# Two coupled LSTM recurrences on one NeuronCore: one PSUM bank per stream and gate kind, gates and cells kept in PSUM

## The chip, the cores and the metric

The kernel runs on one NeuronCore of a Trainium2 chip, as one launch. The metric is the device time of an execution in microseconds (us). Five engines work side by side, each through its own queue in program order: TensorE (PE in the rows; PEld is its weight load), VectorE (DVE), ScalarE (ACT), GpSimd (POOL) and SyncE (SP). They meet through semaphores: an instruction raises one when it ends, another waits until it has reached a value. SBUF is the large on-chip memory. PSUM is the small one that TensorE writes into, eight banks of 2 KB per partition.

## The reference, cut to what matters

The model is a chain of token mixer, encoder/decoder LSTM, expert layer, graph attention and a top-k feed-forward over 4 sequences of 1101 tokens. Only the LSTM is touched. It has two encoder recurrences (one runs forward over the tokens, one backward), then a decoder recurrence that starts from their last states, with hidden size 128.

```python
def step(carry, xw):
    h, c = carry
    z = xw + h @ U
    i, f, g, o = jnp.split(z, 4, axis=-1)
    i = jax.nn.sigmoid(i)
    f = jax.nn.sigmoid(f)
    g = jnp.tanh(g)
    o = jax.nn.sigmoid(o)
    c = f * c + i * g
    h = o * jnp.tanh(c)
    return ((h, c), h)
...
h_fwd = _lstm(x @ Wf + bf, Uf, reverse=False)
h_bwd = _lstm(x @ Wb + bb, Ub, reverse=True)
latent = jnp.concatenate([h_fwd, h_bwd], axis=-1)
rep = jnp.broadcast_to(latent[:, None, :], (x.shape[0], x.shape[1], 2 * H))
dec = _lstm(rep @ Wd + bd, Ud, return_sequences=True)
return dec @ Wo + bo
```

So there are 1101 steps in which the two encoder streams go side by side, and after them 1101 steps of the decoder alone. Each step needs the h of the one before.

## The kernel before, in words

**State.** Class `ScanStream` holds one recurrence: `fwd`, `bwd` (both with `shared=True`) or `dec`. Hidden units lie on the 128 partitions, the 4 sequences on columns, so every vector operation of a step is 128x4, or 128x12 for a scan that carries a step of three columns per sequence. Sigmoids are made with tanh: gates come out as tanh of half their input, and the kernel adds 1 where it uses them.

**One step of a stream, on TensorE** (`pe_step`). The 16 products of U with h are added into PSUM: h is held as a high part `out_sub` and a low part `out_rest`, U in three parts. The forget gate's products go to bank `z_f`, those of the input, candidate and output gates to `z_ig` (in the decoder the output gate has `z_o`). `f_ready` is raised when the forget gate is complete, `ig_ready` or `o_ready` when the others are.

**On ScalarE** (`act_step`): tanh of `z_f` into `forget` (L497), tanh of two gates into `cell_by` (L500), tanh of the output gate into `out_by` (L505), and once the cell is there tanh of the cell into `out_by` (L508).

**On VectorE**: `dve_forget` (L513) makes (forget + 1) times `c_half` into `cell_add`; `dve_cell` (L519) is a scan over `cell_by` and `cell_add` that writes `cell`; `dve_out` (L526) makes `out_scaled`; `dve_half` (L534) makes `c_half` from `cell` for the next step; `dve_state` (L538) makes the high part of the new h and raises `hi_ready`, for which TensorE's next step waits; `dve_low` (L547) makes the low part.

**Where things lie before.** `forget`, `cell_by`, `cell_add`, `c_half` are in SBUF in all three streams. `cell` is in SBUF in the encoder and in a PSUM bank of its own in the decoder. `z_f` and `z_ig` have two banks each per stream, used in turn by groups of four steps.

**Seeds.** Before a step's products can be added, its bank columns must hold the part of z that does not depend on h. In the encoder `seed` writes it for four steps at once, by three products with the inputs (L787) and one with the bias (L789) for a gate. One gate is seeded after each step of a stream, into the bank that the stream is not using. In the decoder the seeds are products of `z_in` with an identity (L909).

**Order.** Everything is in the order written out by hand: `step` in `encoder` interleaves the two streams on each engine, `time_loop` unrolls `BODY` steps (32; 16 in the encoder as `ENC_BODY`) in a hardware loop and the rest after it. Inside a loop the values that semaphores are compared with are t+1, 2(t+1) and the like. They depend on the loop's counter, so they are computed into registers on each engine's queue: the built program has REGISTER_ALU and ISA rows for it. Where a register instruction stands right behind a `wait_ge`, the builder hangs the wait on the register instruction, and the compute instruction comes after it. The expert stage has that pattern already, in one of the two halves of its loop body. Here is VectorE's order there in the kernel before (`x_hid` is raised by TensorE; L1349 is the ReLU; the first half has the register instruction, the second has not).

```order
L1348 REGISTER_ALU [waits x_hid]
L1349 TENSOR_SCALAR hid<-exH 128x512 [waits x_res]
...
L1346 REGISTER_ALU
L1349 TENSOR_SCALAR hid<-exH 128x512 [waits x_res,x_hid]
```

The same alternation stands on ScalarE at L1408/L1409 (`res<-exY`, wait `x_res`). The store of `res` behind it (L1412) waits for `x_copied`: in the loop through an ISA row ahead of the DMA, in the unrolled turns ahead of the loop directly on the DMA.

Of the kernel before, what the change touches and what calls it, by code (L numbers as in the profile page):

```python
# [22 lines left out]
P = 128  # L23
B = 4
# [16 lines left out]
BODY = 8 * GROUP  # L41
ENC_BODY = 4 * GROUP
LOOPS = T // BODY
TAIL = T - LOOPS * BODY
FRONT = BODY
# [358 lines left out]
class ScanStream:  # L404


    def __init__(self, nc, ctx, tag, reverse=False, shared=False):
# [6 lines left out]
        def banks(name):  # L414
            return [ctx.enter_context(nc.psum_tensor(f"{name}{i}{tag}", [P, BANK], F32)) for i in range(2)]
# [35 lines left out]
    def z_of(self, k, g, width=B):  # L451
        bank, pitch, at = self.columns(g)
        s = GROUP - 1 - k % GROUP if self.reverse else k % GROUP
        return bank[k // GROUP % 2][:, s * pitch + at:s * pitch + at + width]

    def z_group(self, group, g, gates=1):

        bank, pitch, at = self.columns(g)
        z = bank[group % 2][:, 0:GROUP * pitch].rearrange("p (t n) -> p t n", t=GROUP)
        return z[:, :, at:at + gates * B]  # L460

    def clear(self, dve):

        dve.memset(self.cell_by[:, :, :], 0.0)
        dve.memset(self.cell_add[:, :, :], 1.0)
        dve.memset(self.c_half[:, :], 0.0).then_inc(self.forget_inputs, 1)
# [57 lines left out]
    def dve_out(self, dve, t):  # L524
        dve.wait_ge(self.o_done, t + 1)
# [189 lines left out]
def encoder(nc, a, c, ctx, h_last, COLS):  # L715
# [61 lines left out]
    def _(pe):  # L777
        def seed(d, group, first_t, gates):
# [5 lines left out]
            for g in gates:  # L784
                out = s.z_group(group, g)
                for i, (W, x) in enumerate(pairs):
                    pe.matmul(out, W[:, g * H:(g + 1) * H], x, start=(g in (0, 1) and i == 0), stop=False,  # L787
                              skip_group_check=True)
                pe.matmul(out, cells.bias[d][:, g * H:(g + 1) * H], pick[:, :].rearrange("p (t n) -> p t n", t=GROUP),  # L789
                          start=False, stop=True, skip_group_check=True)  # L790

        for d in range(2):
            seed(d, 0, 0, range(GATES))
# [24 lines left out]
    def _(dve):  # L818
# [4 lines left out]
        fwd.dve_low(dve, -1)  # L823

        def step(t, k, j):
# [4 lines left out]
            fwd.dve_cell(dve, t)  # L830
            fwd.dve_out(dve, t)
            fwd.dve_half(dve, t)
# [3 lines left out]
            bwd.dve_cell(dve, t)  # L836
            bwd.dve_out(dve, t)
            bwd.dve_half(dve, t)
# [7 lines left out]
def decoder(nc, a, c, ctx, h_last, hist):  # L846
# [82 lines left out]
    def _(dve):  # L929
        s.clear(dve)  # L930
        s.dve_state(dve, -1)
        s.dve_low(dve, -1)

# [1021 lines left out]
```

## Time and profile before

| | us |
|---|---|
| median of 3 runs | 4445.53 |
| lowest, highest | 4444.42, 4452.27 |
| the profiled execution, its own time | 4455.51 |
| its span, first to last instruction | 4453.8 |
| encoder loop (both streams, 1101 steps) | about 270 to 2011 |
| decoder loop (1101 steps) | about 2018 to 3675 |

The page gives these busy shares of the span: TensorE 67%, VectorE 66%, ScalarE 46%, GpSimd 7%. A busy share tells little here. In the decoder all of them stand at 0.3 to 0.6, and still nothing can go faster, since each step is one chain through TensorE, ScalarE, VectorE, ScalarE, VectorE and back. The thing to read is the timeline of one step: the start of each instruction, and how long after the start of its predecessor on the chain it comes. The page's own chain that ended last covers only the last 2% of the span and says nothing of the loops.

### The profile page before, as it was taken

The numbers are of one execution on the slowest core, as the hardware profiler recorded it, in microseconds if no ns is written. First come the engines' busy times: TensorE is split into PE (matmuls) and PEld (weight loads), VectorE is DVE, ScalarE is ACT, GpSimd is POOL, SyncE is SP. The second block draws the span as 40 slices with busy tenths as digits, with TensorE's granted clock in tenths as the row PEclk, the third lists the DMA queues.
The fourth block names the chain that finished last, engine by engine and source line by source line (L and its number), as shares of the span: only waits on it lengthen the run. The fifth ranks groups of instructions, "written<-read, shape, count | busy, mean of one in ns | idle before, by whom it ended". The sixth has DMA issues, their size and how long they took to land. (4 is left out here: it accounts for less than half of the span.)

```text
span 4453.8 us, 181421 instructions
## 1 busy us (share of the span) xinstructions
PE 2995.3 (67%) x66333; PEld 2469.7 (55%) x66335; DVE 2944.2 (66%) x21838; ACT 2038.3 (46%) x13497; POOL 311.6 (7%) x662
## 2 busy tenths in 40 slices
PE   7969999999999999994444444444444443284476
PEld 3348888888888888884333333333333333184222
DVE  1268888888888888885555555555555556221387
ACT  1057777777777777773333333333333331011143
POOL 5000000000000000000000000000000000534200
PEclk8755555555555555555555555555555555555586
DMA  2020000000000000002000000000000000032000
GB/s 71 0 82 0 0 0 0 0 0 0 0 0 0 0 0 0 0 0 39 0 0 0 0 0 0 0 0 0 0 0 0 0 0 1 20 86 47 10 0 12
DMA packets 77975, 41.25 MB, mean 9 GB/s; under 512 B 64928, under 2 KB 72160, under 8 KB 76896
## 3 DMA queue, kind: packets, MB, share of 16 engines
q1 hardware_dynamic: 55361, 31.38, 2.6%
q10 hardware_dynamic: 17952, 4.46, 0.4%
q0 software_dynamic: 4608, 4.73, 0.4%
q8 instruction: 29, 0.48, 0.0%
q14 instruction: 25, 0.20, 0.0%
HBM read 23.60 MB, written 16.95 MB: 9 GB/s over the span
## 5 line engine op out<-in xcount | busy, mean ns | idle before, releaser
L477 PE MATMUL z_f_dec<-out_sub_dec,U 128*128 128x4 f16 x3303 | 266.1, 173 | 932.2 <-DVE out_sub_dec L538 932.1
L477 PEld LDWEIGHTS z_f_dec<-out_sub_dec,U 128*128 128x128 bf16 (+1 forms) x3303 | 175.1, 109 | 1033.8 <-DVE out_sub_dec L538 1033.8
L497 ACT ACTIVATE forget_dec<-z_f_dec 128x4 f32<-128x4 f32 x1101 | 191.0, 174 | 770.0 <-PE z_f_dec L477 770.0
L477 PE MATMUL z_ig_bwd<-out_sub_bwd,U 128*128 128x4 f16 x9909 | 530.1, 166 | 0.0
L477 PE MATMUL z_ig_fwd<-out_sub_fwd,U 128*128 128x4 f16 x9909 | 511.1, 166 | 2.0 <-issue 2.0
L513 DVE SCALAR_TENSOR_TENSOR cell_add_dec<-forget_dec,c_half_dec 128x4 f32<-128x4 f32 x1101 | 182.2, 165 | 467.5 <-ACT forget_dec L497 467.5
L477 PEld LDWEIGHTS z_ig_bwd<-out_sub_bwd,U 128*128 128x128 bf16 (+1 forms) x9909 | 457.7, 105 | 0.0
L477 PEld LDWEIGHTS z_ig_fwd<-out_sub_fwd,U 128*128 128x128 bf16 (+1 forms) x9909 | 442.7, 104 | 2.1 <-issue 2.1
L477 PE MATMUL z_ig_dec<-out_sub_dec,U 128*128 128x4 f16 x6606 | 360.7, 166 | 0.0
L508 ACT ACTIVATE out_by_fwd<-cell_fwd 128x4 f32<-128x4 f32 x1101 | 229.1, 208 | 220.7 <-DVE cell_fwd L519 220.7
L477 PE MATMUL z_ig_fwd<-out_rest_fwd,U 128*128 128x4 f16 x3303 | 329.6, 166 | 0.0
L477 PE MATMUL z_ig_bwd<-out_rest_bwd,U 128*128 128x4 f16 x3303 | 329.5, 166 | 0.0
L508 ACT ACTIVATE out_by_dec<-cell_dec 128x4 f32<-128x4 f32 x1101 | 193.7, 176 | 296.0 <-DVE cell_dec L519 296.0
L508 ACT ACTIVATE out_by_bwd<-cell_bwd 128x4 f32<-128x4 f32 x1101 | 229.1, 208 | 212.0 <-DVE cell_bwd L519 212.0
L538 DVE TENSOR_TENSOR out_sub_dec<-out_scaled_dec,out_by_dec 128x4 f16<-128x4 f32 x1102 | 188.3, 171 | 192.0 <-ACT out_by_dec L508 192.0
L477 PE MATMUL z_f_fwd<-out_sub_fwd,U 128*128 128x4 f16 x3303 | 263.4, 173 | 66.0 <-DVE out_sub_fwd L538 0.3
L477 PEld LDWEIGHTS z_ig_dec<-out_sub_dec,U 128*128 128x128 bf16 (+1 forms) x6606 | 292.5, 104 | 0.0
L477 PE MATMUL z_f_bwd<-out_sub_bwd,U 128*128 128x4 f16 x3303 | 265.7, 173 | 37.2 <-DVE out_sub_bwd L538 14.9
L477 PEld LDWEIGHTS z_ig_bwd<-out_rest_bwd,U 128*128 128x128 f16 x3303 | 259.3, 104 | 0.0
L477 PEld LDWEIGHTS z_ig_fwd<-out_rest_fwd,U 128*128 128x128 f16 x3303 | 258.8, 104 | 0.0
L477 PEld LDWEIGHTS z_f_fwd<-out_sub_fwd,U 128*128 128x128 bf16 (+1 forms) x3303 | 173.0, 108 | 142.5 <-DVE out_sub_fwd L538 140.8
L538 DVE TENSOR_TENSOR out_sub_bwd<-out_scaled_bwd,out_by_bwd 128x4 f16<-128x4 f32 x1101 | 188.3, 171 | 94.5 <-ACT out_by_bwd L508 22.2
(363 smaller groups left out, 10670.6 us busy)
## 6 DMA issues: line engine op xcount, KB each, us to landing
raw<-slots SPq DMA_DIRECT2D x68, 128.0 KB, 2.3
slots<-zeros SPq DMA_DIRECT2D x8, 1024.0 KB, 10.1
answers<-res ACTq DMA_DIRECT2D x34, 128.0 KB, 2.1
gamma<-in_L_tok_d_gamma_batched SPq DMA_DIRECT2D x8, 512.0 KB, 7.9
expert_w<-in_L_ffn_W SPq DMA_DIRECT2D x1, 2048.0 KB
slots<-XN,slot POOLq DMA_INDIRECT x72, 2.1
got<-answers,slot POOLq DMA_INDIRECT x72, 2.4
out_h<-R SPq DMA_DIRECT2D x4, 256.0 KB
```

The source lines that it names most:

```text
L477: return pe.matmul(out, U[part][:, g * H:(g + 1) * H], h, start=False, stop=last, skip_group_check=True)
L497: act.activation(self.forget[:, :], self.z_of(k, 1), ACT.Tanh, scale=1.0 / Z_SCALE)\
L508: act.activation(self.out_by[:, :, 2], self.cell[:, :, 2], ACT.Tanh, scale=0.5).then_inc(self.state_inputs, 1)
L513: dve.scalar_tensor_tensor(self.cell_add[:, :, 2], self.forget[:, :], 1.0, self.c_half[:, :], ALU.add, ALU.mult).then_inc(self.cell_inputs, 1)
L538: dve.tensor_tensor(self.out_sub[:, :, 2], self.out_scaled[:, :], self.out_by[:, :, 2], ALU.mult)\
```

## The change

- Memory: `ScanStream` takes a PSUM bank `state` with `cell` and `forget`, and a PSUM bank `gates` with `cell_by`, in all three streams. The encoder pays for them with its z banks: `z_f` and `z_igo` are now one bank each per stream, in which 16 steps (`PASS`) have columns of their own.
- Seeds in the encoder: a table says behind which of 16 steps which gate is seeded for which later group; the seeds of a stream are issued behind the other stream's products, after a wait on `o_done`. Behind steps 4 and 5 there is none, behind step 7 there are three gates at once. The bias product comes first. The number of products is the same.
- Waits: ScalarE's forget activation now also waits for `forget_inputs` >= 2t+1, that is until `c_half` of the step before is made. `dve_half` waits for the tanh of the cell in all streams, and its place in the encoder's VectorE order is after the other stream's scan. An initial `dve_half` replaces the memset of `c_half`.
- The decoder's loop body `BODY` is 24 steps (45 turns and 21 steps after them) where it was 32 (34 turns and 13).

```diff
-BODY = 8 * GROUP
+BODY = 6 * GROUP
 ENC_BODY = 4 * GROUP
+PASS = ENC_BODY
...
-FRONT = BODY
+FRONT = 8 * GROUP
...
-        self.forget = sb("forget", [P, B])
-        self.cell_by = sb("cell_by", [P, B, 3])
+        state, gates = bank("state"), bank("gates")
+        self.cell = state[:, 0:3 * B].rearrange("p (b k) -> p b k", k=3)
+        self.forget = state[:, 4 * B:5 * B]
+        self.cell_by = gates[:, 0:3 * B].rearrange("p (b k) -> p b k", k=3)
         self.cell_add = sb("cell_add", [P, B, 3])
-        self.cell = sb("cell", [P, B, 3]) if shared else \
-            ctx.enter_context(nc.psum_tensor("cell" + tag, [P, BANK], F32))[:, 0:3 * B].rearrange("p (b k) -> p b k", k=3)
...
-        self.z_f = banks("z_f")
-        self.z_ig = banks("z_ig")
-        self.z_o = self.z_ig if shared else banks("z_o")
+        if shared:
+            self.z_f, self.z_ig = [bank("z_f")], [bank("z_igo")]
+            self.z_o = self.z_ig
+        else:
+            self.z_f, self.z_ig, self.z_o = ([bank(f"{n}{i}") for i in range(2)] for n in ("z_f", "z_ig", "z_o"))
...
     def act_step(self, act, t, k):
         act.wait_ge(self.f_ready, t + 1)
+        act.wait_ge(self.forget_inputs, 2 * t + 1)
         act.activation(self.forget[:, :], self.z_of(k, 1), ACT.Tanh, scale=1.0 / Z_SCALE)\
...
     def dve_half(self, dve, t):
-        if self.shared:
-            dve.wait_ge(self.cell_done, t + 1)
-        else:
-            dve.wait_ge(self.state_inputs, 2 * (t + 2))
+        dve.wait_ge(self.state_inputs, 2 * (t + 2))
...
+        seeds = {15: ((1,), 16), 0: ((0,), 4), 1: ((2,), 4), 2: ((3,), 4), 3: ((1,), 4),
+                 6: ((1,), 8), 7: ((0, 2, 3), 8), 8: ((0,), 12), 9: ((2,), 12), 10: ((3,), 12), 11: ((1,), 12),
+                 12: ((0,), 16), 13: ((2,), 16), 14: ((3,), 16)}
...
+        def seeds_behind(d, t, k):
+
+            if k in seeds:
+                gates, at = seeds[k]
+                pe.wait_ge(streams[d].o_done, t + 2)
+                seed(d, t - k + at, at, gates, CLEARS.get(gates) == at)
...
         def step(t, k, j):
-            for d, s in enumerate(streams):
-                s.pe_step(pe, U[d], t, k)
-
-
-                seed(d, k // GROUP + 1, t - k % GROUP + GROUP, [k % GROUP])
+            fwd, bwd = streams
+            fwd.pe_step(pe, U[0], t, k)
+            seeds_behind(1, t - 1, (k - 1) % PASS)
+            bwd.pe_step(pe, U[1], t, k)
+            seeds_behind(0, t, k)
...
             bwd.dve_low(dve, t - 1)
             fwd.dve_cell(dve, t)
+            bwd.dve_half(dve, t - 1)
             fwd.dve_out(dve, t)
-            fwd.dve_half(dve, t)
             fwd.dve_state(dve, t)
             bwd.dve_forget(dve, t)
             fwd.dve_low(dve, t)
             bwd.dve_cell(dve, t)
+            fwd.dve_half(dve, t)
             bwd.dve_out(dve, t)
-            bwd.dve_half(dve, t)
```

**ScalarE, a step inside the encoder's loop, before:**

```order
L496 REGISTER_ALU
L497 ACTIVATE forget_fwd<-z_f_fwd 128x4 [waits f_ready_fwd]
L500 ACTIVATE cell_by_fwd<-z_ig_fwd 128x2x4 [waits o_ready_fwd]
L505 ACTIVATE out_by_fwd<-z_ig_fwd 128x4
L508 ACTIVATE out_by_fwd<-cell_fwd 128x4 [waits cell_done_fwd]
L497 ACTIVATE forget_bwd<-z_f_bwd 128x4 [waits f_ready_bwd]
```

and after (`state` holds `forget` and `cell`, `gates` holds `cell_by`):

```order
L505 REGISTER_ALU
L506 ISA [waits f_ready_fwd]
L507 ACTIVATE state_fwd<-z_f_fwd 128x4 [waits forget_inputs_fwd]
L510 ACTIVATE gates_fwd<-z_igo_fwd 128x2x4 [waits o_ready_fwd]
L515 ACTIVATE out_by_fwd<-z_igo_fwd 128x4
L518 ACTIVATE out_by_fwd<-state_fwd 128x4 [waits cell_done_fwd]
L507 ACTIVATE state_bwd<-z_f_bwd 128x4 [waits forget_inputs_bwd,f_ready_bwd]
```

The new threshold 2t+1 needs a register, and the instruction that computes it stands behind the wait for `f_ready_fwd`, which now hangs on it. In the backward stream the register is there already: the wait for `forget_inputs_bwd` comes first and alone, and the one for `f_ready_bwd` stays on the activation. The decoder's loop has the forward form in each of its 24 steps (`L506 ISA [waits f_ready_dec]`). In the steps after the loops the thresholds are constants and no ISA row stands there.

**TensorE, around a seed inside the encoder's loop, before:**

```order
L477 MATMUL z_ig_bwd<-out_rest_bwd,U 128x4
L787 MATMUL z_f_bwd<-x,W_1 128x16 x3
L789 MATMUL z_f_bwd<-pick,bias 128x16
L479 REGISTER_ALU
L477 MATMUL z_f_fwd<-out_sub_fwd,U 128x4 [waits hi_ready_fwd]
```

and after:

```order
L486 MATMUL z_igo_bwd<-out_rest_bwd,U 128x4
L808 REGISTER_ALU
L793 MATMUL z_igo_fwd<-pick,bias 128x4x4 [waits o_done_fwd]
L796 MATMUL z_igo_fwd<-x,W_0 128x4x4 x3
L486 MATMUL z_f_fwd<-out_sub_fwd,U 128x4 [waits hi_ready_fwd]
```

The seed behind a stream's products now belongs to the other stream and waits for its output gate; its length is the same four products.

## Rows read from the trace of the kernel before

**Rows 1.** Windows of L508 only: start and end, length, ACT busy (count), PEclk.

```profile
1000.00:1500.00 500.00, 132.72 (x638) 0.50 0.00 0
2500.00:3000.00 500.00, 58.42 (x332) 0.50 0.00 0
```

**Rows 2.** Timeline, one forward step in the encoder: start, length, engine, line, operation.

```profile
1004.38 0.16 PEld L477 LDWEIGHTS z_f_fwd<-out_sub_fwd,U 128*128 128x128 bf16 x3 [0.18 <-DVE out_sub_fwd L538]
...
1004.82 0.17 ACT L497 ACTIVATE forget_fwd<-z_f_fwd 128x4 f32<-128x4 f32 x1
...
1005.01 0.18 ACT L500 ACTIVATE cell_by_fwd<-z_ig_fwd 128x8 f32<-128x8 f32 x1
1005.03 0.17 DVE L513 SCALAR_TENSOR_TENSOR cell_add_fwd<-forget_fwd,c_half_fwd 128x4 f32<-128x4 f32 x1
...
1005.23 0.18 DVE L519 TENSOR_TENSOR_SCAN cell_fwd<-cell_by_fwd,cell_add_fwd 128x12 f32<-128x12 f32 x1
...
1005.45 0.21 ACT L508 ACTIVATE out_by_fwd<-cell_fwd 128x4 f32<-128x4 f32 x1 [0.19 <-DVE cell_fwd L519]
...
1005.69 0.17 DVE L538 TENSOR_TENSOR out_sub_fwd<-out_scaled_fwd,out_by_fwd 128x4 f16<-128x4 f32 x1
...
1005.91 0.15 PEld L477 LDWEIGHTS z_f_fwd<-out_sub_fwd,U 128*128 128x128 bf16 x3 [0.18 <-DVE out_sub_fwd L538]
```

**Rows 3.** Timeline, one step of the decoder.

```profile
2501.43 0.17 ACT L497 ACTIVATE forget_dec<-z_f_dec 128x4 f32<-128x4 f32 x1 [0.70 <-PE z_f_dec L477]
...
2501.64 0.16 DVE L513 SCALAR_TENSOR_TENSOR cell_add_dec<-forget_dec,c_half_dec 128x4 f32<-128x4 f32 x1 [0.42 <-ACT forget_dec L497]
2501.83 0.19 DVE L519 TENSOR_TENSOR_SCAN cell_dec<-cell_by_dec,cell_add_dec 128x12 f32<-128x12 f32 x1
...
2502.06 0.17 ACT L508 ACTIVATE out_by_dec<-cell_dec 128x4 f32<-128x4 f32 x1 [0.27 <-DVE cell_dec L519]
2502.27 0.17 DVE L538 TENSOR_TENSOR out_sub_dec<-out_scaled_dec,out_by_dec 128x4 f16<-128x4 f32 x1 [0.17 <-ACT out_by_dec L508]
```

**Rows 4.** Groups by line: operation, shapes, count, busy us, mean ns, idle before.

```profile
L519 DVE TENSOR_TENSOR_SCAN cell_dec<-cell_by_dec,cell_add_dec 128x12 f32<-128x12 f32 x1101 | 211.5, 192 | 37.4
...
L534 DVE TENSOR_SCALAR c_half_fwd<-cell_fwd 128x4 f32<-128x4 f32 x1101 | 187.6, 170 | 0.0
...
L519 DVE TENSOR_TENSOR_SCAN cell_bwd<-cell_by_bwd,cell_add_bwd 128x12 f32<-128x12 f32 x1101 | 183.6, 167 | 0.0
...
L534 DVE TENSOR_SCALAR c_half_dec<-cell_dec 128x4 f32<-128x4 f32 x1101 | 158.3, 144 | 0.2 <-issue 0.2
...
L877 DVE TENSOR_TENSOR z_full<-z_ps,b_dec 128x16 f32<-128x16 f32 x1 | 0.2, 175 | 3.9 <-PE z_ps L869 3.9
...
L399 DVE TENSOR_TENSOR z_rest<-z_full,z_in 128x16 f32<-128x16 f32 x1 | 0.2, 175 | 0.0
```

**Rows 5.** The same view of ScalarE: tanh of the cell.

```profile
L508 ACT ACTIVATE out_by_fwd<-cell_fwd 128x4 f32<-128x4 f32 x1101 | 229.1, 208 | 220.7 <-DVE cell_fwd L519 220.7
...
L508 ACT ACTIVATE out_by_dec<-cell_dec 128x4 f32<-128x4 f32 x1101 | 193.7, 176 | 296.0 <-DVE cell_dec L519 296.0
```

**Rows 6.** Timeline of the expert loop: TensorE's exY groups.

```profile
3963.22 2.20 PE L1390 MATMUL exY<-expert_w,hid 128*128 x8
...
3967.78 1.81 PE L1390 MATMUL exY<-expert_w,hid 128*128 x8
```

**Rows 7.** ScalarE in the same stretch, and its store.

```profile
3965.55 0.39 ACT L1409 ACTIVATE res<-exY 128x256 f32<-128x256 f32 x1 [2.80 <-PE exY L1390]
3966.09 0.38 ACTq L1412 DMA_DIRECT2D answers<-res  x1
...
3969.62 0.38 ACT L1409 ACTIVATE res<-exY 128x256 f32<-128x256 f32 x1 [2.39 <-PE exY L1390]
```

**Rows 8.** ScalarE in an unrolled turn ahead of that loop.

```profile
3921.53 0.39 ACT L1409 ACTIVATE res<-exY 128x256 f32<-128x256 f32 x1 [3.36 <-PE exY L1390]
3921.94 0.44 ACTq L1412 DMA_DIRECT2D answers<-res  x1
```

More of the change, by code:

```diff
@@ L412, in sem, with bank @@
             return ctx.enter_context(nc.semaphore(name + tag))
[L414 to L415 removed]
+        def bank(name):
+            return ctx.enter_context(nc.psum_tensor(name + tag, [P, BANK], F32))
         self.reverse, self.shared = reverse, shared
[L418 to L419 removed]
+        state, gates = bank("state"), bank("gates")
+        self.cell = state[:, 0:3 * B].rearrange("p (b k) -> p b k", k=3)
+        self.forget = state[:, 4 * B:5 * B]
+        self.cell_by = gates[:, 0:3 * B].rearrange("p (b k) -> p b k", k=3)
         self.cell_add = sb("cell_add", [P, B, 3])
[L421 to L422 removed]
         self.c_half = sb("c_half", [P, B])
@@ L452, in z_of, with z_group @@
         bank, pitch, at = self.columns(g)
-        s = GROUP - 1 - k % GROUP if self.reverse else k % GROUP
+        if self.shared:
+            s = k % PASS
+            if self.reverse:
+                s += GROUP - 1 - 2 * (k % GROUP)
+            return bank[0][:, s * pitch + at:s * pitch + at + width]
+        s = k % GROUP
         return bank[k // GROUP % 2][:, s * pitch + at:s * pitch + at + width]
-    def z_group(self, group, g, gates=1):
+    def z_group(self, k, g):
         bank, pitch, at = self.columns(g)
-        z = bank[group % 2][:, 0:GROUP * pitch].rearrange("p (t n) -> p t n", t=GROUP)
-        return z[:, :, at:at + gates * B]
+        z = bank[0][:, k % PASS * pitch:(k % PASS + GROUP) * pitch].rearrange("p (t n) -> p t n", t=GROUP)
+        return z[:, :, at:at + B]
     def clear(self, dve):
@@ L465, in clear @@
         dve.memset(self.cell_add[:, :, :], 1.0)
-        dve.memset(self.c_half[:, :], 0.0).then_inc(self.forget_inputs, 1)
+        dve.memset(self.cell[:, :, :], 0.0)
+        dve.memset(self.forget[:, :], 0.0).then_inc(self.o_done, 1)
         dve.memset(self.out_sub[:, :, :], -H_SCALE)
@@ L524, in dve_out @@
     def dve_out(self, dve, t):
-        dve.wait_ge(self.o_done, t + 1)
+        dve.wait_ge(self.o_done, t + 2)
         dve.tensor_scalar(self.out_scaled[:, :], self.out_by[:, :, 1], 1.0, H_SCALE, ALU.add, ALU.mult)\
@@ L783, in seed @@
                      for W, x in ((cells.W12[d], x1), (cells.W12[d], x2), (cells.W13[d], x31))]
-            for g in gates:
-                out = s.z_group(group, g)
+            for n, g in enumerate(gates):
+                out = s.z_group(k, g)
+                pe.matmul(out, cells.bias[d][:, g * H:(g + 1) * H], pick[:, :].rearrange("p (t n) -> p t n", t=GROUP),
+                          start=(clears and n == 0), stop=False, skip_group_check=True)
                 for i, (W, x) in enumerate(pairs):
[L787 to L790, printed above, removed]
+                    pe.matmul(out, W[:, g * H:(g + 1) * H], x, start=False, stop=(i == 2), skip_group_check=True)
+        seeds = {15: ((1,), 16), 0: ((0,), 4), 1: ((2,), 4), 2: ((3,), 4), 3: ((1,), 4),
+                 6: ((1,), 8), 7: ((0, 2, 3), 8), 8: ((0,), 12), 9: ((2,), 12), 10: ((3,), 12), 11: ((1,), 12),
+                 12: ((0,), 16), 13: ((2,), 16), 14: ((3,), 16)}
+        CLEARS = {(1,): 16, (0, 2, 3): 8}
+        def seeds_behind(d, t, k):
[3 more added lines that the diff above has]
+                seed(d, t - k + at, at, gates, CLEARS.get(gates) == at)
+        seed(0, 0, 0, (1,), True)
         for d in range(2):
-            seed(d, 0, 0, range(GATES))
+            seed(d, 0, 0, (0, 2, 3), True)
         def step(t, k, j):
-            for d, s in enumerate(streams):
-                s.pe_step(pe, U[d], t, k)
-                seed(d, k // GROUP + 1, t - k % GROUP + GROUP, [k % GROUP])
+            fwd, bwd = streams
[3 more added lines that the diff above has]
+            seeds_behind(0, t, k)
         time_loop(pe, step, ENC_BODY)
@@ L823, in _ @@
         fwd.dve_low(dve, -1)
+        fwd.dve_half(dve, -1)
         def step(t, k, j):
@@ L932, in _ @@
         s.dve_low(dve, -1)
+        s.dve_half(dve, -1)
         def step(t, k, j):
```

2 lines of the change are left out of this document (1 added, 1 removed).

## The prediction

> **What bounds the kernel now.** I read first how often the tanh of the cell starts in a stretch [rows 1]. In 500 us of the encoder there are 638, so 319 steps of two streams and 1.567 us a step; in 500 us of the decoder 332, so 1.506 us a step. 1101 steps of each are 1725 + 1658 = 3383 of the 4453.8 us, and the change touches nothing else. Next I read the timeline of one step in each loop. The reader is to see starts, not lengths: on a chain through five instructions, the distance between two starts is the length of the first plus what a semaphore takes.
>
> Encoder, forward stream [rows 2]: products start at 1004.38, forget tanh 0.44 later, cell_add 0.21, scan 0.20, tanh of the cell 0.22, new h 0.24, next products 0.22: 1.53 in all. This is the step that nothing disturbs; the mean is 1.567. The remaining 0.037 a step are where TensorE computes register values for seeds and where the loop turns. Two paths meet at the scan: forget tanh, cell_add, scan is 0.21 + 0.20; from the other tanh (1005.01) it is 0.22 after a start that waits for the products. Both end together at 1005.23, so a delay of the forget tanh alone is a delay of the scan.
>
> Decoder [rows 3]: forget tanh, 0.21 to cell_add, 0.19 to the scan, 0.23 to the tanh, 0.21 to the new h: 0.84 in all, and 0.67 of the 1.506 are left for the way over TensorE to the next forget tanh. The mean is that of an undisturbed step, the loop's turns included. ScalarE idles 0.70 ahead of the forget tanh, so it waits for TensorE's semaphore with its instruction at hand.
>
> Both loops are thus bound by latency, and what counts in a change is what it adds to or takes from the distances of these chains, times 1101.
>
> **The change part by part.**
>
> *The wait for f_ready on a register instruction.* This is the largest term, and it does not stand in the diff but in the order: in the forward stream and in the decoder an ISA row now carries the wait for f_ready, and the activation comes behind it. When TensorE's semaphore arrives, the queue must first run the register instruction and then issue the activation, which before stood ready with the wait on it. What that costs, the expert loop shows. There the same ScalarE activation has the wait on a register instruction in every second turn. The exY products that end at 3963.22 + 2.20 = 3965.42 are followed by the activation at 3965.55, 0.13 later; those that end at 3967.78 + 1.81 = 3969.59 by one at 3969.62, 0.03 later [rows 6, 7]. So 0.10 for a REGISTER_ALU that waits. I lay the late one to the register form because both forms alternate in the order, as the gaps do in the trace. For an ISA row that waits there is the store: activation end 3965.94 to DMA 3966.09 is 0.15 [rows 7], and with the wait on the DMA itself 3921.92 to 3921.94 is 0.02 [rows 8]. So 0.13, with the address computed in it. Bounds 0.09 and 0.13 (starts are read to 0.01). I take 0.10, from the row of an activation.
>
> *ScalarE writes forget and cell_by to PSUM.* No row of before writes PSUM from ScalarE. Nearest is the reading side: the same tanh takes 208 ns with the cell in SBUF and 176 from PSUM [rows 5], 32 less. Bounds 0 and -0.032 on the distance to cell_add; I take the middle, -0.016, since there is no row for the write. [...]
>
> *VectorE reads forget and cell_by from PSUM.* An addition of two tensors of 128x16 takes 175 ns with one of them in PSUM and 175 with both in SBUF [rows 4]. I take 0. A one-input operation is faster from PSUM, 144 against 170 ns, and a scan that writes PSUM is slower, 192 against 167 [rows 4]; so bounds -0.026 and +0.025.
>
> The Trainium skill, page "VectorE: DVE Perf Modes", section "The TRN2 errata — SBUF-src ops pay a fixed extra latency per instruction", speaks against the change: it gives 58 cycles of fixed cost for a source in SBUF and 120 for one in PSUM, at 0.96 GHz an estimate of 65 ns for each such read. Two reads on the chain would by that add 0.13 a step, some 286 us over 2202 steps. The equal 175 ns rows disagree, and the sum goes by them.
>
> *The encoder's cell in PSUM.* The tanh reads it 0.032 faster [rows 5]. The scan that writes it passes on to the tanh after 0.23 in the decoder [rows 3] and 0.22 in the encoder [rows 2]: +0.01. The decoder has this already: 0.
>
> *Seeds.* As many products as before, behind a wait for o_done that was raised most of a step earlier: 0. What is queued behind that wait is the next products, and they would be late if it were. Behind step 7 stand eight products more. Three weight loads span 0.16 and one is about 0.10 long, so one each 0.03, together 0.2, against an idle time of 0.18 ahead of the next products [rows 2]. That is up to 0.05 once in 16 steps, 3 us: in the range. If the idle time were gone, it would be 0.2 in 16 steps, 14 us.
>
> *VectorE's moved c_half and ScalarE's second wait.* c_half is made 0.1 to 0.3 us after its old place; the forget tanh that now waits for it is more than that away in both encoder streams, and in the decoder the place is unchanged. ScalarE's other instructions are behind that wait; if it were late, the other stream's tanh would be too. 0, covered by the 0.44 over TensorE [rows 2].
>
> *BODY 24.* 11 more turns in the decoder. Its mean (1.506) is that of an undisturbed step, so a turn costs nothing now: 0.
>
> *Sum.* Decoder: 0.10 - 0.016 = 0.084 for 45 x 24 = 1080 steps, +91 us; the 21 steps behind the loop have constants, -0.016 each, 0 us. Encoder, forward chain: 1.53 + 0.10 - 0.016 - 0.032 + 0.01 = 1.592. The backward chain has no ISA row and becomes shorter than that, so it gives way, and with it some of the 0.037 of disturbance is hidden; I keep 0.021. Mean 1.613, +0.046 for 1101 steps, +51 us. Together +142 on the profiled 4455.5, which is 4597. The profiled execution is 10 us above the median of the three runs without a profile (4445.5), and those are what is measured: 4587.
>
> Bounds of this case: with 0.09, -0.032 and -0.026 the decoder gains 0.032 a step (+35) and the encoder -0.006 (-7): +28, 4474. With 0.13, 0 and +0.025 the decoder has 0.155 (+167) and the encoder 0.13 + 0.025 - 0.032 + 0.025 = 0.148 (+163): +330, 4776. Both ends need all terms on one side.
>
> **The rivals.** *The register instruction costs little here, and the kernel is faster.* The place is the same ISA row; the condition is that it runs within the 0.03 that a semaphore takes anyway. It has only counter-evidence in the 0.13 against 0.03 of the expert loop [rows 6, 7], but that is another stage with other data. Then the decoder gains 0.016 a step (-18) and the encoder 0.016 + 0.032 - 0.01 = 0.038 (-42): 4445 - 60 = 4386. The two cases part where the cost c makes the sum zero: 1080(c - 0.016) + 1101(c - 0.054) = 0, c = 0.035. A much larger gain from ScalarE's writes would lead to the same side: it needs 0.07 more than I take, over twice the difference of the reading side. Chance of both 0.18.
>
> *Break-even*, the low bound and a little more: 0.06.
>
> *VectorE pays for each PSUM operand.* For: the scan that writes PSUM is 25 ns longer [rows 4]. Against: 175 equals 175. With 0.025 on both reads of the chain, 0.05 for 2181 steps is +109 on the forecast: 4696. Chance 0.08. By the rule of the skill's VectorE page above it would be more than twice that.
>
> *The seeds spoil TensorE's slack.* Then all of the 0.037 stays (+18) and step 7 costs 14: 4619, inside the forecast. Chance 0.13, part of its side.
>
> **How the numbers follow.** Forecast 0.55, seeds 0.13, VectorE 0.08, break-even 0.06, faster 0.18. The forecast's own range is 4500 to 4680. The range that should hold 8 in 10 reaches up to 4700, over the VectorE case, and down to 4440, over break-even; the faster case is left out. About 0.2% (9 us) is what a measurement of this kernel can tell from no change. Faster by more than that 0.19, within 0.05, slower 0.76.
>
> **What would show it.** In the changed profile: the distance from the first forward products to the forget tanh is 0.54 instead of 0.44, in the decoder's new h to forget tanh 0.77 instead of 0.67, while the backward stream keeps 0.44; in the 21 steps behind the decoder's loop it is back at the old value. If it stays 0.44 everywhere, the first term is wrong. The distance forget tanh to cell_add is 0.19 (0.16 with a larger gain of writes), cell_add to scan 0.20 (0.225 and more if PSUM reads cost). The encoder's tanh of the cell takes 176 ns. The tanh of the cell in the encoder starts some 620 times in 500 us and in the decoder 314 times. The prediction is wrong if the ISA row costs under 0.035, or if ScalarE's writes gain several times 0.016.

## The result, and the profile after

The changed kernel takes 4534.55 us (median of 4 runs, 4532.84 to 4540.47), the kernel before 4444.98 in the same session (4443.33 to 4452.27): 1.0196 times as long, 95% interval 1.0183 to 1.0209. That is +90 us; the forecast was +142. The profiled spans differ by 85: 4538.8 against 4453.8.

How often the tanh of the cell (now L518) starts in the two stretches, as in [rows 1]:

```profile
1000.00:1500.00 500.00, 110.94 (x632) 0.50 0.00 0
2500.00:3000.00 500.00, 56.04 (x319) 0.50 0.00 0
```

The reader divides: 500/316 = 1.582 us a step in the encoder (1.567 before) and 500/319 = 1.567 in the decoder (1.506 before). 0.015 x 1101 + 0.061 x 1080 = 17 + 66 = 83 us, of the 85 by which the spans differ. What lies ahead of the two recurrences took some 4 us more, what lies behind them some 2 us less.

The timeline of a decoder step after, which answers to [rows 3]; `state` is where `forget` and `cell` now lie:

```profile
2501.29 0.17 DVE L545 TENSOR_TENSOR out_sub_dec<-out_scaled_dec,out_by_dec 128x4 f16<-128x4 f32 x1 [0.15 <-ACT out_by_dec L518]
...
2501.51 0.16 PEld L486 LDWEIGHTS z_f_dec<-out_sub_dec,U 128*128 128x128 bf16 x3 [0.98 <-DVE out_sub_dec L545]
...
2502.04 0.16 ACT L507 ACTIVATE state_dec<-z_f_dec 128x4 f32<-128x4 f32 x1 [0.78 <-PE z_f_dec L486]
...
2502.23 0.16 DVE L523 SCALAR_TENSOR_TENSOR cell_add_dec<-state_dec,c_half_dec 128x4 f32<-128x4 f32 x1 [0.49 <-ACT state_dec L507]
2502.43 0.19 DVE L529 TENSOR_TENSOR_SCAN state_dec<-gates_dec,cell_add_dec 128x12 f32<-128x12 f32 x1
...
2502.65 0.17 ACT L518 ACTIVATE out_by_dec<-state_dec 128x4 f32<-128x4 f32 x1 [0.30 <-DVE state_dec L529]
2502.86 0.17 DVE L545 TENSOR_TENSOR out_sub_dec<-out_scaled_dec,out_by_dec 128x4 f16<-128x4 f32 x1 [0.15 <-ACT out_by_dec L518]
```

From the new h to the forget tanh it is now 0.75 us, where 0.67 were left before, and ScalarE's idle time ahead of that tanh is 0.78 instead of 0.70. From the forget tanh to `cell_add` it is 0.19 instead of 0.21. The other distances are those of before to 0.01.

The encoder's forward step, which answers to [rows 2], with the backward stream's products and forget tanh between:

```profile
1004.97 0.16 PEld L486 LDWEIGHTS z_f_fwd<-out_sub_fwd,U 128*128 128x128 bf16 x3
...
1005.49 0.16 ACT L507 ACTIVATE state_fwd<-z_f_fwd 128x4 f32<-128x4 f32 x1
...
1005.68 0.16 DVE L523 SCALAR_TENSOR_TENSOR cell_add_fwd<-state_fwd,c_half_fwd 128x4 f32<-128x4 f32 x1
...
1005.70 0.16 PEld L486 LDWEIGHTS z_f_bwd<-out_sub_bwd,U 128*128 128x128 bf16 x3
...
1005.76 0.17 DVE L554 TENSOR_TENSOR_SCAN out_rest_bwd<-out_by_bwd,out_sub_bwd 128x12 f16<-128x12 f32 x1
...
1005.88 0.19 DVE L529 TENSOR_TENSOR_SCAN state_fwd<-gates_fwd,cell_add_fwd 128x12 f32<-128x12 f32 x1
...
1005.99 0.10 PEld L486 LDWEIGHTS z_f_bwd<-out_rest_bwd,U 128*128 128x128 f16 x1
...
1006.11 0.18 ACT L518 ACTIVATE out_by_fwd<-state_fwd 128x4 f32<-128x4 f32 x1 [0.26 <-DVE state_fwd L529]
...
1006.23 0.16 ACT L507 ACTIVATE state_bwd<-z_f_bwd 128x4 f32<-128x4 f32 x1
...
1006.54 0.16 PEld L486 LDWEIGHTS z_f_fwd<-out_sub_fwd,U 128*128 128x128 bf16 x3 [0.26 <-DVE out_sub_fwd L545]
```

Products to forget tanh: 0.52 instead of 0.44. The whole step is 1.57 where it was 1.53. The backward stream's forget tanh is as late (1006.23 less 1005.70 is 0.53, before 1005.56 less 1005.12 or 0.44), though its wait for `f_ready_bwd` is on the activation. Most of that arises ahead of it. The load for the low part of h (`out_rest_bwd`) comes 0.29 after the first load, where it was 0.22, since on VectorE `out_rest_bwd` (L554, 1005.76) stands behind the forward stream's `cell_add` (L523, 1005.68), which waits for the forward stream's late tanh.

The groups that answer to [rows 4] and [rows 5], and the tanh of the forget gate (before: 174 ns):

```profile
L507 ACT ACTIVATE state_dec<-z_f_dec 128x4 f32<-128x4 f32 x1101 | 174.0, 158 | 857.8 <-PE z_f_dec L486 857.8
L523 DVE SCALAR_TENSOR_TENSOR cell_add_dec<-state_dec,c_half_dec 128x4 f32<-128x4 f32 x1101 | 179.7, 163 | 538.8 <-ACT state_dec L507 538.8
...
L518 ACT ACTIVATE out_by_fwd<-state_fwd 128x4 f32<-128x4 f32 x1101 | 194.2, 176 | 290.7 <-DVE state_fwd L529 290.7
```

And the seam between the decoder's loop and the 21 steps behind it, ScalarE's timeline of the changed kernel:

```profile
3729.84 0.16 ACT L507 ACTIVATE state_dec<-z_f_dec 128x4 f32<-128x4 f32 x1 [0.78 <-PE z_f_dec L486]
3731.40 0.16 ACT L507 ACTIVATE state_dec<-z_f_dec 128x4 f32<-128x4 f32 x1 [0.78 <-PE z_f_dec L486]
3732.89 0.16 ACT L507 ACTIVATE state_dec<-z_f_dec 128x4 f32<-128x4 f32 x1 [0.70 <-PE z_f_dec L486]
3734.38 0.16 ACT L507 ACTIVATE state_dec<-z_f_dec 128x4 f32<-128x4 f32 x1 [0.70 <-PE z_f_dec L486]
```

Inside one kernel, with the same memory and the same data flow, a step shrinks from 1.56 to 1.49 and the idle time from 0.78 to 0.70 where the ISA row is gone. The other register instructions of the loop are gone there too, but in the kernel before the same seam changes nothing: ScalarE idles 0.70 and a step takes 1.51 on both sides.

### The profile page after: what moved, and what is told of

It is laid out like the page before. It is cut to its first block and busy times, and to the rows that moved or that the text cites. A ratio compares the mean times of both kernels' runs of the same rounds, so it can differ in the third digit from the quotient of the medians.

```text
span 4538.8 us, 187298 instructions
## 1 busy us (share of the span) xinstructions
PE 3026.4 (67%) x66329; PEld 2504.3 (55%) x66331; DVE 2842.7 (63%) x21843; ACT 1890.4 (42%) x13497; POOL 310.9 (7%) x662
## 5 line engine op out<-in xcount | busy, mean ns | idle before, releaser
L486 PE MATMUL z_igo_bwd<-out_sub_bwd,U 128*128 128x4 f16 x9909 | 577.2, 166 | 2.5 <-issue 2.5
L523 DVE SCALAR_TENSOR_TENSOR cell_add_dec<-state_dec,c_half_dec 128x4 f32<-128x4 f32 x1101 | 179.7, 163 | 538.8 <-ACT state_dec L507 538.8
L486 PE MATMUL z_igo_fwd<-out_sub_fwd,U 128*128 128x4 f16 x9909 | 507.4, 166 | 0.0
L486 PEld LDWEIGHTS z_igo_bwd<-out_sub_bwd,U 128*128 128x128 bf16 (+1 forms) x9909 | 498.0, 106 | 2.6 <-issue 2.6
L486 PEld LDWEIGHTS z_igo_fwd<-out_sub_fwd,U 128*128 128x128 bf16 (+1 forms) x9909 | 439.1, 104 | 0.0
L486 PE MATMUL z_igo_bwd<-out_rest_bwd,U 128*128 128x4 f16 x3303 | 329.6, 166 | 0.8 <-issue 0.8
L518 ACT ACTIVATE out_by_dec<-state_dec 128x4 f32<-128x4 f32 x1101 | 193.4, 176 | 327.9 <-DVE state_dec L529 327.9
L486 PE MATMUL z_igo_fwd<-out_rest_fwd,U 128*128 128x4 f16 x3303 | 329.6, 166 | 0.0
L518 ACT ACTIVATE out_by_fwd<-state_fwd 128x4 f32<-128x4 f32 x1101 | 194.2, 176 | 290.7 <-DVE state_fwd L529 290.7
L518 ACT ACTIVATE out_by_bwd<-state_bwd 128x4 f32<-128x4 f32 x1101 | 193.0, 175 | 207.9 <-DVE state_bwd L529 207.9
L486 PEld LDWEIGHTS z_igo_bwd<-out_rest_bwd,U 128*128 128x128 f16 x3303 | 259.7, 104 | 0.9 <-issue 0.9
L486 PEld LDWEIGHTS z_igo_fwd<-out_rest_fwd,U 128*128 128x128 f16 x3303 | 258.6, 104 | 0.0
```

Of the source, the lines that this page charges most:

```text
L486: return pe.matmul(out, U[part][:, g * H:(g + 1) * H], h, start=False, stop=last, skip_group_check=True)
L518: act.activation(self.out_by[:, :, 2], self.cell[:, :, 2], ACT.Tanh, scale=0.5).then_inc(self.state_inputs, 1)
L523: dve.scalar_tensor_tensor(self.cell_add[:, :, 2], self.forget[:, :], 1.0, self.c_half[:, :], ALU.add, ALU.mult).then_inc(self.cell_inputs, 1)
```

## The experiments

The theory: an instruction that stands ahead of the activation and holds the wait that comes last delays the activation each step. The rivals: its register arithmetic is the price, not the wait; any added wait costs; the data in PSUM, or the seeds in turn, cost. "Steps" below are 500 us over the starts of the tanh of the cell in the same two stretches; ratios are to the kernel before as measured beside each run. It took 4452.1 us (the four runs from before_wait to before_control), 4450.8 (gates_sbuf, seeds_only, wait_swapped, wait_best) and 4452.4 (the other four) there, so ratios compare better across rows than times do.

| kernel | median us | ratio, 95% | encoder step | decoder step |
|---|---|---|---|---|
| before | 4444.98 | 1 | 1.567 | 1.506 |
| changed | 4534.55 | 1.0183 to 1.0209 | 1.582 | 1.567 |
| before_wait | 4622.72 | 1.0372 to 1.0406 | 1.645 | 1.587 |
| before_reg | 4615.88 | 1.0356 to 1.0390 | 1.639 | 1.582 |
| before_event | 4595.01 | 1.0314 to 1.0348 | 1.639 | 1.567 |
| before_control | 4455.28 | 1.0000 to 1.0019 | 1.570 | 1.506 |
| two_ahead | 4745.50 | 1.0646 to 1.0681 | 1.701 | 1.639 |
| dve_event | 4626.02 | 1.0374 to 1.0409 | 1.656 | 1.572 |
| gates_sbuf | 4577.41 | 1.0271 to 1.0305 | 1.605 | 1.587 |
| seeds_only | 4434.74 | 0.9950 to 0.9978 | 1.553 | 1.506 |
| wait_swapped | 4451.51 | 0.9989 to 1.0008 | 1.582 | 1.488 |
| wait_best | 4402.78 | 0.9874 to 0.9907 | 1.536 | 1.488 |
| best_cell_sbuf | 4408.99 | 0.9888 to 0.9921 | 1.543 | 1.488 |
| best_enc32 | 4600.00 | 1.0307 to 1.0342 | 1.736 | 1.488 |

**before_wait**: the added wait alone.

```diff
         act.wait_ge(self.f_ready, t + 1)
+        act.wait_ge(self.forget_inputs, 2 * t + 1)
         act.activation(self.forget[:, :], ...)
```

> The kernel before with one added wait: ScalarE's forget tanh also waits for forget_inputs, as the changed kernel has it, and nothing else. In the forward stream and in the decoder an ISA instruction of ScalarE's queue now holds the wait for f_ready, ahead of the activation. My theory (an instruction ahead of the activation that holds the late wait costs some 0.08 us a step): decoder from 1.506 to about 1.589 us a step, x 1080 = +90; encoder undisturbed forward step 1.53 + 0.083 = 1.61, with about 0.01 to 0.02 of disturbance 1.63, +0.06 x 1101 = +66; together 4445 + 156 = 4600, range 4560 to 4620. Rival (the data in PSUM or the order of the seeds is what slows the changed kernel): 4445, within 0.2%.

Measured: 4622.72, just above the range, which ended at 4620. Windows and decoder:

```profile
1000.00:1500.00 500.00, 126.43 (x608) 0.50 0.00 0
2500.00:3000.00 500.00, 55.38 (x315) 0.50 0.00 0
```

```profile
2502.41 0.16 PEld L477 LDWEIGHTS z_f_dec<-out_sub_dec,U 128*128 128x128 bf16 x3 [1.08 <-DVE out_sub_dec L539]
...
2502.94 0.17 ACT L498 ACTIVATE forget_dec<-z_f_dec 128x4 f32<-128x4 f32 x1 [0.78 <-PE z_f_dec L477]
```

The decoder's step grows by 0.081 (1.587 - 1.506), all of it between products and forget tanh (0.53), as in the changed kernel. The encoder's grows by 0.078, more than I gave it: its disturbances don't hide any of it. With this wait alone the kernel stands at 1.039 of before and with the whole change at 1.020, so all else in the change together is a gain.

**before_reg, before_event, before_control**: which part of that costs. The added wait is on `state_inputs`, which has long been reached.

```diff
         act.wait_ge(self.f_ready, t + 1)
+        act.wait_ge(self.state_inputs, t + 2)      # before_reg
```

```diff
+        act.wait_ge(self.state_inputs, t + 1)      # before_event
         act.wait_ge(self.f_ready, t + 1)
```

```diff
         act.wait_ge(self.f_ready, t + 1)
+        act.wait_ge(self.state_inputs, t + 1)      # before_control
```

> The kernel before with one added wait on ScalarE, for a value of state_inputs that has long been reached, placed behind the wait for f_ready so that a plain register instruction, with a smaller computation than the ISA instruction, holds f_ready ahead of the forget tanh in the forward stream and in the decoder. My theory (it is the late wait ahead of the activation that costs): as before_wait within 0.02 us a step, 4560 to 4620. Rival (the work of that ISA instruction is what costs): well below before_wait, 4445 to 4500.

> The kernel before with the same satisfied wait placed ahead of the wait for f_ready: now an event-semaphore instruction that computes nothing waits for f_ready, ahead of the forget tanh of all three streams, the backward one too. My theory: a bare wait ahead of the activation costs some 0.08 us as well: decoder +90, encoder +0.08 less a part of its disturbance in both streams, +60 to +88; 4590 to 4625. Rival (the register arithmetic of the instruction is the price, a bare wait is free): 4445 to 4460.

> The kernel before with the same extra wait as before_event but behind the wait for f_ready: the extra instruction waits for the semaphore that has long been reached, and the forget tanh itself keeps the wait for f_ready. My theory: it runs while TensorE works, so 4445 within 0.2%. Rival (each additional wait on ScalarE costs a step some 0.08, whichever semaphore it holds): 4600 as the others.

Measured: 4615.88, 4595.01 and 4455.28. before_control and before_event have the same instructions, an event-semaphore row and an activation, and only which of the two holds `f_ready` differs: nothing against 0.061 a step of the decoder. Here the added wait as such is free; the late wait ahead of the activation is not. That rules out both rivals, arithmetic alone and any added wait. Yet the arithmetic has a share, and the profile's rows of ScalarE's own queue give it. The lines are those of before_wait, before_reg and before_event, which hold `f_ready` (count: ns shortest/median/longest; the profile calls the ISA row FUSED_REGOPS and the plain register instruction ALU_OP):

```profile
L497 ACTq FUSED_REGOPS  x2176: 37/37/43, 273.8 to 3823.2; - x198
```

```profile
L497 ACTq ALU_OP  x2176: 35/35/40, 275.5 to 3815.2; - x198
```

```profile
L497 ACTq EVENT_SEMAPHORE  x3303: 17/17/17, 274.0 to 3814.6; - x195
```

37, 35 and 17 ns of their own, and 81, 76 and 61 ns a step: each time 41 to 44 ns more than the instruction lasts. The semaphore events in the traces show the same directly. From the raising of `f_ready_dec` to the start of the forget tanh it takes 22 ns in the kernel before, where the activation holds the wait, and 104, 101 and 82 ns in these three (medians over the decoder's loop). From the start of the row to the start of the tanh it is 83, 80 and 62 ns, which is the row's own length and 45 to 46 more. The Trainium skill, page "Perfetto Trace Analysis", section "DVE / Act Engine Instruction (TENSOR_ADD, Activation, etc)", has the sequencer decode an activation and push it into a wait queue in which it then waits. The runs agree: an activation that already waits starts 22 ns after the semaphore. That the 45 ns are the decoding and pushing of an activation which the row ahead held up is inferred; no run takes them apart.

**two_ahead**: two such instructions.

```diff
+        act.wait_ge(self.state_inputs, t + 1)
         act.wait_ge(self.f_ready, t + 1)
+        act.wait_ge(self.state_inputs, t + 2)
```

> The kernel before with two added waits for state_inputs, both long satisfied, around the wait for f_ready: in the forward stream and in the decoder a bare event-semaphore instruction waits for f_ready, then a register instruction follows, then the forget tanh. before_event showed 0.061 us a step of the decoder for the first of these alone. If the price is one restart of the activation's issue, the second instruction adds only its own short run, under 0.03: decoder 1.567 to 1.597 us a step. If each instruction ahead of the activation that runs after the late semaphore costs its full 0.06 to 0.08: decoder 1.63 to 1.65, 4445 + 2 x 150 = 4740.

Measured: 4745.5. The decoder's step is 1.639 (x305 in 500 us), +0.133, and the idle time ahead of the forget tanh is 0.83:

```profile
2501.94 0.15 PEld L477 LDWEIGHTS z_f_dec<-out_sub_dec,U 128*128 128x128 bf16 x3 [1.13 <-DVE out_sub_dec L540]
...
2502.52 0.17 ACT L499 ACTIVATE forget_dec<-z_f_dec 128x4 f32<-128x4 f32 x1 [0.83 <-PE z_f_dec L477]
```

0.061 for the event and 0.072 for the register instruction behind it: each pays in full. An event (17 ns) and an ALU row (35) with 42 each are 136, and from the semaphore to the tanh it is 156 ns, 134 more than the 22.

**dve_event**: the same on VectorE.

```diff
     def dve_forget(self, dve, t):
+        dve.wait_ge(self.state_inputs, t + 1)
         dve.wait_ge(self.forget_inputs, 2 * (t + 1))
```

> The kernel before with a wait for state_inputs, long satisfied, added on VectorE ahead of cell_add's wait for forget_inputs: in all three streams a bare event-semaphore instruction of VectorE's queue now holds the late wait for ScalarE, ahead of cell_add. If the price belongs to queues in general: decoder 1.506 + 0.06 = 1.567 us a step (+66) and the encoder +0.04 to +0.06 (+44 to +66): 4560 to 4590. If it belongs to ScalarE alone: 4450.

Measured: 4626.02, above the range, because the encoder loses 0.089 a step, more than the decoder's 0.066. Forget tanh to `cell_add`, 0.21 before, is 0.28:

```profile
2502.48 0.17 ACT L497 ACTIVATE forget_dec<-z_f_dec 128x4 f32<-128x4 f32 x1 [0.70 <-PE z_f_dec L477]
2502.76 0.17 DVE L514 SCALAR_TENSOR_TENSOR cell_add_dec<-forget_dec,c_half_dec 128x4 f32<-128x4 f32 x1 [0.50 <-ACT forget_dec L497]
```

```profile
L513 DVEq EVENT_SEMAPHORE  x3269: 21/21/21, 278.4 to 3844.6; - x193
```

21 ns of its own and 66 a step: 45 more, as on ScalarE. From ScalarE's semaphore to `cell_add` it is 93 ns where it was 24. Why the encoder pays more than the decoder here is not settled.

**gates_sbuf** and **seeds_only**: the rest of the change in two pieces. gates_sbuf is the changed kernel with the first edit; seeds_only has both edits, the encoder's cell in SBUF and no second wait on ScalarE.

```diff
-        self.forget = state[:, 4 * B:5 * B]
-        self.cell_by = gates[:, 0:3 * B].rearrange("p (b k) -> p b k", k=3)
+        self.forget = sb("forget", [P, B])
+        self.cell_by = sb("cell_by", [P, B, 3])
```

```diff
+        self.cell = sb("cell", [P, B, 3]) if shared else state[:, 0:3 * B]...
...
-        act.wait_ge(self.forget_inputs, 2 * t + 1)
```

> The changed kernel with forget and cell_by back in SBUF; waits, seeds and the cell as changed. My theory: ScalarE's activations get 0.016 longer and VectorE's additions stay: decoder 1.567 + 0.016 (+17), encoder + 0.016 (+18), 4534 + 35 = 4570. Rival (VectorE's reads from PSUM cost something that the writes' gain hides): 4534 or below.

> The seeds in turn, the banks, VectorE's order and the loop body of 24 as changed, but forget, cell_by and the encoder's cell in SBUF and without ScalarE's second wait. My theory: none of these edits costs, and the encoder loses a part of its disturbance of 0.037 a step: decoder 1.506, encoder 1.545 to 1.567, 4420 to 4450. Rival (the seeds in turn or the moved c_half slow the loops): above 4460.

Measured: 4577.41 and 4434.74, both as expected. Of gates_sbuf:

```profile
1000.00:1500.00 500.00, 109.40 (x623) 0.50 0.00 0
2500.00:3000.00 500.00, 55.25 (x315) 0.50 0.00 0
```

and of seeds_only:

```profile
1000.00:1500.00 500.00, 134.14 (x644) 0.50 0.00 0
2500.00:3000.00 500.00, 58.30 (x332) 0.50 0.00 0
```

In the decoder gates_sbuf stands exactly where before_wait does (1.587), and the changed kernel 0.020 below: that is what `forget` and `cell_by` in PSUM bring. seeds_only has the decoder of before (1.506, so the loop body of 24 is free) and an encoder 0.014 faster: the seeds in turn and the moved `c_half` gain together. No run parts the two.

**wait_best**: the changed kernel with the two waits in the other order in the forward stream and the decoder, so that the register instruction ahead of the activation waits for `forget_inputs`, which comes early, and the activation keeps `f_ready`. **wait_swapped** has them in that order in the backward stream too, where a bare event row then holds `f_ready`.

```diff
-        act.wait_ge(self.f_ready, t + 1)
-        act.wait_ge(self.forget_inputs, 2 * t + 1)
+        first = (self.f_ready, t + 1), (self.forget_inputs, 2 * t + 1)
+        for semaphore, value in (first if self.reverse else first[::-1]):
+            act.wait_ge(semaphore, value)
```

> The changed kernel with the forget tanh's two waits in the other order in the forward stream and in the decoder, so that the ISA instruction ahead of the activation waits for forget_inputs, which comes early, and the activation itself keeps f_ready, as in the backward stream. My theory (all of the loss is the late wait ahead of the activation): decoder 1.567 - 0.083 = 1.485 us a step, 20 us below the kernel before; encoder forward step 1.57 - 0.08 = 1.49, mean about 1.53 with disturbance, 40 us below; together 4385, range 4360 to 4430. Rival (memory placement and seeds cost something themselves): 4445 to 4535.

> As wait_best, but with the waits in the other order in the backward stream too, where a bare event-semaphore instruction then waits for f_ready ahead of the activation. My theory: decoder as wait_best (1.485); the encoder's backward stream now has the 0.08 that the forward stream is rid of, so the encoder stays near the changed kernel's 1.58: 4534 - 90 = 4445, range 4420 to 4460. Rival (the encoder's pace is set by its forward stream alone): as wait_best.

Measured: wait_best 4402.78, 1.1% faster than before; wait_swapped 4451.51, no difference. The decoder of wait_best:

```profile
2501.87 0.16 PEld L486 LDWEIGHTS z_f_dec<-out_sub_dec,U 128*128 128x128 bf16 x3 [0.90 <-DVE out_sub_dec L546]
...
2502.31 0.16 ACT L508 ACTIVATE state_dec<-z_f_dec 128x4 f32<-128x4 f32 x1 [0.70 <-PE z_f_dec L486]
2502.51 0.16 DVE L524 SCALAR_TENSOR_TENSOR cell_add_dec<-state_dec,c_half_dec 128x4 f32<-128x4 f32 x1 [0.41 <-ACT state_dec L508]
```

The 0.44 and 0.70 of the kernel before are back, with as many rows ahead of the activation as in the changed kernel; it is the plain register row that stands right ahead of it now and holds `forget_inputs`, up 210 ns before the tanh. wait_swapped has the same decoder, and the encoder of the changed kernel (1.582): one stream of two with the late wait ahead, whichever, holds both back.

The encoder of wait_best did not get all of it back (the semaphore events show it, medians over its loop). There both register rows stand right behind the backward stream's tanh of the cell, and the forward stream's forget tanh starts 163 ns after that one. By then `f_ready_fwd` has been up for 42 ns, where 22 is what an activation needs, so the tanh comes 0.02 us later than its products allow, behind rows whose own wait has been met. In the backward stream `forget_inputs_bwd` is raised 83 ns ahead of the forget tanh, just what an event row that holds the last wait takes. So the second wait costs nothing in the decoder, but binds in the encoder.

**best_cell_sbuf**: wait_best with the encoder's cell in SBUF (`self.cell = sb(...) if shared`).

> wait_best with the encoder's cell back in SBUF, the decoder untouched. If the tanh's 0.032 and the scan's +0.01 stand on the encoder's chain: 1.536 + 0.022 = 1.558, +24, 4427. If the encoder with waits in this order is bound elsewhere (both streams together on ScalarE): under +8, 4403 to 4411.

Measured: 4408.99, 6 us above wait_best. The saving of the tanh is nearly hidden: 0.007 a step where 0.022 would stand on the chain. With the cell in SBUF `f_ready` is up for only 23 ns at the forget tanh in both streams, so the products come last again. With the cell in PSUM the rows and the second wait do, as shown above; no run removes them.

**best_enc32**: wait_best with a body of 32 steps in the encoder.

```diff
-ENC_BODY = 4 * GROUP
-PASS = ENC_BODY
+ENC_BODY = 8 * GROUP
+PASS = 4 * GROUP
...
         def seeds_behind(d, t, k):
+            k %= PASS
```

> wait_best with the encoder's loop body 32 steps long instead of 16, its seeds as before every 16 steps. In wait_best's trace a turn of the encoder's loop costs 0.5 us over 16 undisturbed steps of 1.505 (16 steps take 24.59 us). Half of the 68 turns go: 34 x 0.5 = 17 us off, 4386. If the turn's cost is something else that stays (the refill of the seeds): 4403.

Measured: 4600.00, 197 us slower than wait_best where 17 were to be gained. TensorE at one turn, idle for nothing the profile names, and then again:

```profile
1056.23 0.24 PE L486 MATMUL z_f_fwd<-out_sub_fwd,U 128*128 128x4 f16 x3 [3.54 <-issue]
...
1059.53 0.17 PE L486 MATMUL z_igo_fwd<-out_rest_fwd,U 128*128 128x4 f16 x1 [2.85 <-issue]
```

and the DMA view of 1000 to 1100 us, of best_enc32 and of wait_best:

```profile
DMA packets 33, 0.46 MB, mean 5 GB/s; under 512 B 0, under 2 KB 0, under 8 KB 0
...
q8 instruction: 23, 0.38, 1.6%
q14 instruction: 10, 0.08, 0.3%
```

```profile
DMA packets 0, 0.00 MB, mean 0 GB/s; under 512 B 0, under 2 KB 0, under 8 KB 0
```

The longer body fetches its instructions from memory all the time, the shorter one never in this stretch. At the turn itself TensorE's branch instruction, 208 ns long in wait_best, lasts 3.65 us (medians over the turns), and VectorE's first row behind its branch comes after 2.80 us instead of 0.29, while ScalarE's comes after 0.24 in both. The two waits of TensorE shown above, 3.54 and 2.85 a turn of 32 steps, are the 0.2 a step. That the fetch is what they wait for is inferred from these rows and the DMA views together; no run changed it by itself. The step inside the body stays at 1.51. Matmuls and weight loads of the same kernel in 30 us (PE, then PEld):

```profile
1020.00:1050.00 30.00, 28.75 (x797) 25.69 (x794) 25.30 (x237) 21.50 (x158) 0.00 (x0) 0.50 0.02 4
```

1591 records in 30/1.51 = 19.9 steps are 80 a step, 1280 in a body of 16 and 2560 in one of 32. The Trainium skill, page "Runtime: NRT & Kernel Launch", section "Instruction fetch mechanics", gives TensorE room for 2048 instructions and says that a taken branch whose target isn't in the window forces a fetch first. The traces agree as far as they go: one body is below that and the other above, and only the other fetches. The views do not say for which engine each queue fetches. I had looked at what a turn costs and not at how long the body may be.

## Why the prediction was right, and where it was off

**Direction and place.** The kernel is slower, through the instruction that waits for `f_ready` ahead of the forget tanh, in the forward stream and the decoder. The seam at 3731.40, before_wait and wait_best show it three times over: the row gone, the row alone, the row with the other wait. The size was too large, +142 for +90.

**Its sum against the runs**, us a step:

| term | predicted | measured | from |
|---|---|---|---|
| wait on the ISA row, decoder | +0.10 | +0.081 | before_wait - before |
| forget, cell_by in PSUM, decoder | -0.016 | -0.020 | changed - gates_sbuf |
| decoder | +0.084 | +0.061 | |
| wait on the ISA row, encoder | +0.10 | +0.078 | before_wait - before |
| forget, cell_by in PSUM, encoder | -0.016 | -0.023 | changed - gates_sbuf |
| cell in PSUM | -0.032 + 0.01 | -0.026 | gates_sbuf - seeds_only - 0.078 |
| seeds and order: disturbance | -0.016 | -0.014 | seeds_only - before |
| encoder | +0.046 | +0.015 | |

The -0.026 is what is left over, with the wait taken at its price in the kernel before. Alone the cell in PSUM was worth 0.007 (best_cell_sbuf - wait_best), since there something else came last; the encoder's terms do not simply add.

**The step that was off: the price of the wait.** It was read as 0.10 from the expert loop's REGISTER_ALU, bounded by 0.09 and 0.13. Here the same kind of row costs 0.076 and the ISA row 0.081, below both bounds. The reading took the ends of TensorE's rows, and those are modelled. By the semaphore events of the kernel before, the expert loop's activation starts 22 ns after TensorE raises `x_res` where it holds that wait itself, and 108 ns after where the REGISTER_ALU does: 0.086, and that row lasts 43 ns where the ones here last 35 and 37. The upper bound of 0.13 was no price of one row either: ahead of that DMA stand two, an ISA row with the wait and a MOVE behind it (37 and 29 ns). 0.019 x 1080 + 0.022 x 1101 = 45 of the 59 us between 142 and the 83 of the windows. The PSUM terms, each 0.004 to 0.007 short, are 16, and the seeds 2 the other way.

**ScalarE's writes to PSUM.** The middle of the bounds, -0.016, was the duration's change to the nanosecond (174 to 158), and the chain got 0.020 to 0.023. The Trainium skill, page "ScalarE: Activation LUTs", section "Step-by-step: what each stage is for", calls PSUM the lower-latency destination; these rows agree.

**VectorE's reads from PSUM.** Taken as 0: `cell_add` takes 163 ns where it took 165 in gates_sbuf, and the scan of the decoder 190 where it took 192. The rival of 0.05 a step falls. So does the 0.13 a step, an estimate that followed from the Trainium skill, page "VectorE: DVE Perf Modes", section "The TRN2 errata — SBUF-src ops pay a fixed extra latency per instruction".

**The seeds.** The rival "the seeds spoil TensorE's slack" falls: seeds_only is 0.2 to 0.5% faster than before. The step's reason for the -0.016 was another one than the runs show, though. I thought that the backward stream gives way and hides disturbance; before_wait hides none, and the gain comes with the encoder's new order (seeds_only). The size agreed by luck.

**ScalarE's second wait.** Taken as 0, since `c_half` was to be ready well before each forget tanh. That holds in the decoder (290 ns) and in the forward stream (186 ns), and missed in the backward stream: `c_half_bwd` is made behind the forward stream's late scan, `forget_inputs_bwd` rises 83 ns before the tanh, and with the event row of 17 ns between, it is this wait that ends last, some 10 ns after the one for `f_ready_bwd` alone would have.

**Signs named beforehand.** 0.54 from products to forget tanh: 0.52 in the forward stream. New h to forget tanh 0.77: 0.75. The 21 steps behind the loop at the old value: they are. The backward stream was to keep 0.44, and that missed (0.53): the low part of its h and its `c_half` are made on VectorE behind operations that wait for the forward stream's late tanh, so it does not give way but runs at the forward stream's pace. Starts in 500 us: 632 for 620, 319 for 314.

**The rival "the register instruction costs little"** needed a price under 0.035; the cheapest form measured 0.061. Its side of the zero is nevertheless where wait_best stands: 48 us below the kernel before, for the 60 worked out there. Those 60 leave out the 0.016 of disturbance that the break-even at 0.035 counts; with it they would have been 77.

## What to carry to other kernels

Where an instruction on a latency chain needs two waits, look in the built order at which one it keeps: it should keep the one that comes last, and the instruction ahead should hold the early one. Here two lines in the other order are worth 3% (0.989 against 1.020 of before). Cost such a step from the order and from the queue's own rows, not from the diff, and take a price out of a loop's mean over hundreds of steps rather than from two starts elsewhere.

## What the runs showed of the hardware that was not expected

- An instruction of the queue that runs behind the late semaphore delays what follows by its own recorded length plus some 0.04 us: 17, 35 and 37 ns cost 61, 76 and 81 on ScalarE, 43 cost 86 there in the expert loop, 21 cost 66 on VectorE, and two in a row cost 133. A bare event row is not free.
- The same row ahead of the activation, with a semaphore that was reached before, costs nothing that can be measured in the decoder (1.506 and 1.506). It is not free in wait_best's encoder: the forget tanh comes 0.02 us later than it could where two such rows stand right behind another activation and `f_ready` comes before they are through.
- A loop body of 32 encoder steps costs some 0.2 us a step over one of 16 (1.736 against 1.536), with instruction packets on two DMA queues through the whole loop; the decoder's body could be 32 or 24 steps with no difference (1.506 in both).
